# Counting edge keys: two of eight one-hot rows per group of four tiles written by ScalarE

### What is the reference?

```python
edge_index = jnp.stack([src, dst])           # 25,000 edges, node numbers below 50,000
h = relu(layernorm(x))
x = x + L0(h, edge_index, ...)               # attention: segment_sum over edge_index[0], twice
h = relu(layernorm(x))
x = x + L1(h, edge_index, ...)               # GCN: segment_sum over edge_index[1]
```

### What does the change do?

For tiles 1 and 3 of each group, VectorE writes only the low digit's row. ScalarE writes the high digit's row of both: it squares the difference of the digit and 0 to 255 for each of the two tiles into `apart`, then takes the rectifier of 1 minus that square for both tiles at once. ScalarE's squares wait for its last rectifier, its rectifier for its squares and for TensorE's use of the group before. TensorE waits for ScalarE too at tiles 1 and 3.

```diff
@@ -228,6 +228,7 @@
         below = sb("below", [P, P])
         earlier = sb("earlier", [P, ET * P])
         oh = sb("onehot", [P, 2 * ET, 2, DIG], BF16)
+        apart = sb("digit_apart", [P, 2, DIG])
         cnt = sb("cnt", [P, 2, 2, DIG])
         inc = sb("inc", [P, 2, 2, DIG])
         onesw = sb("onesw", [P, DIG])
@@ -273,6 +274,8 @@
         turned = sem("keys_turned")
         ke_ready = sem("ke_ready")
         oh_ready = sem("onehot_ready")
+        apart_ready = sem("digit_apart_ready")
+        oh_act = sem("onehot_by_act")
         oh_used = sem("onehot_used")
         cnt_ready = sem("cnt_ready")
         aux_ready = sem("aux_ready")
@@ -438,8 +441,8 @@
             dve.wait_ge(consts, 1)
             dve.tensor_scalar(npcol[:, :], pcol[:, :], -1.0, None, ALU.mult).then_inc(npcol_ready, 1)
 
-            def onehots(tile, j, l, ready):
-                for d in range(2):
+            def onehots(tile, j, l, ready, digits=2):
+                for d in range(2 - digits, 2):
                     o = dve.tensor_scalar(oh[:, j, d, :], iota[:, :], ke[:, 1 + d, l, bass.ds(tile, 1)], None, ALU.is_equal)
                 o.then_inc(ready, 1)
 
@@ -449,7 +452,7 @@
                     n = base_tile + j + l * NT
                     if not first:
                         need(dve, oh_used, n + 1 - ET)
-                    onehots(base_tile + j, j, l, oh_ready)
+                    onehots(base_tile + j, j, l, oh_ready, 2 - j % 2)
 
             for l in range(2):
                 count_tiles(0, l, l == 0)
@@ -532,6 +535,27 @@
             for kind in range(3):
                 act.wait_ge(turned, kind + 1)
                 nc.scalar.copy(ke[:, kind, :, :].rearrange("p l t -> p (l t)"), hist[kind][:, 0:2 * NT]).then_inc(ke_ready, 1)
+            act.wait_ge(ke_ready, 3)
+            act.wait_ge(consts, 1)
+
+            def count_share(base_tile, l, first):
+                n = base_tile + l * NT
+                need(act, oh_act, n)
+                for j in (1, 3):
+                    nc.scalar.activation(apart[:, j // 2, :], iota[:, :], ACT.Square, scale=-1.0,
+                                         bias=ke[:, 1, l, bass.ds(base_tile + j, 1)]).then_inc(apart_ready, ET // 2)
+                if not first:
+                    need(act, oh_used, n)
+                need(act, apart_ready, n + ET)
+                nc.scalar.activation(oh[:, 1:ET:2, 0, :], apart[:, :, :], ACT.Relu, bias=c["ones"][:, 0:1],
+                                     scale=-1.0).then_inc(oh_act, ET)
+
+            for l in range(2):
+                count_share(0, l, l == 0)
+                with act.Fori(ET, NT - 2 * ET + 1, ET) as i:
+                    count_share(i, l, False)
+                count_share(NT - ET, l, False)
+
             act.wait_ge(aux_root, 1)
             nc.scalar.activation(aux[:, 1, :, :], aux[:, 1, :, :], ACT.Sqrt).then_inc(aux_root, 1)
 
@@ -577,6 +601,8 @@
                 for j in range(ET):
                     n = base_tile + j + l * NT
                     need(pe, oh_ready, n + 1)
+                    if j % 2:
+                        need(pe, oh_act, n - j + ET)
                     for h in range(2):
                         o = pe.matmul(hist[2 * l + h][:, 0:DIG], oh[:, j, 0, h * P:(h + 1) * P], oh[:, j, 1, :],
                                       start=first and j == 0, stop=last and j == ET - 1)
```

### What did one profiled run look like?

The page is one execution under the profiler, slowest core; times in us unless marked ns, Lnnn a source line. Parts: engine busy times, 40 slices in busy tenths (PEclk is TensorE's granted clock), DMA queues, the critical chain, the costliest instruction groups (busy, mean ns, idle before and its releaser), DMA issues. The chain is left out here.

```text
span 4635.7 us, 81798 instructions
## 1 busy us (share of the span) xinstructions
PE 3710.8 (80%) x17865; PEld 2866.7 (62%) x17865; DVE 3422.5 (74%) x12813; ACT 2583.3 (56%) x7452; POOL 2609.2 (56%) x3390
## 2 busy tenths in 40 slices
PE   7888177877777767777774888888799996999997
PEld 2366166766666656555553666667577774776665
DVE  7999299999999965555553777778589994665655
ACT  0155177777777753232221455556599994655554
POOL 0077455555555547777775777777300005777775
PEclk9999599999999986666665899999899997999999
DMA  1033477777777754444443443334266664333342
GB/s 32 19 99 101 52 242 232 230 232 236 227 231 239 227 157 130 127 129 125 129 127 91 112 114 111 113 111 118 71 205 215 214 214 122 100 109 112 114 116 79
DMA packets 529978, 668.27 MB, mean 144 GB/s; under 512 B 132902, under 2 KB 391760, under 8 KB 529736
## 3 DMA queue, kind: packets, MB, share of 16 engines
q1 hardware_dynamic: 435656, 436.67, 31.3%
q0 software_dynamic: 94080, 229.20, 17.0%
HBM read 330.69 MB, written 356.05 MB: 148 GB/s over the span
## 5 line engine op out<-in xcount | busy, mean ns | idle before, releaser
L1976 POOL DMA_INDIRECT g_src_rows<-x_rows,g_gather_idx x196 | 191.7, 978 | 577.0 <-DMA g_gather_idx<-lists 512.0
L1344 POOL DMA_INDIRECT dst_rows<-embed,gather_idx x392 | 390.2, 995 | 153.4 <-issue 118.9
L1344 POOL DMA_INDIRECT src_rows<-embed,gather_idx x392 | 380.3, 970 | 119.5 <-issue 117.3
L1547 ACT COPY carry<-ps_a 32x136 f32<-32x136 f32 x392 | 103.9, 265 | 591.2 <-PE ps_a L1646 581.7
L1095 PE MATMUL ps_x<-w2c,e1T 128*128 128x256 f32 (+1 forms) x782 | 223.7, 427 | 246.4 <-DVE x L929 245.8
L1058 PE MATMUL ps_hth<-r,rw 128*128 128x256 f32 x1564 | 376.0, 392 | 0.4 <-ACT rw L991 0.4
L1858 PE MATMUL n_ps_z<-n_wsum,n_hT 128*128 128x256 f32 x1564 | 359.8, 380 | 0.0
L1058 PEld LDWEIGHTS ps_hth<-r,rw 128*128 128x128 f32 x1564 | 312.0, 200 | 48.9 <-ACT rw L991 1.2
L1095 PEld LDWEIGHTS ps_x<-w2c,e1T 128*128 128x128 f32 (+1 forms) x782 | 151.1, 207 | 289.9 <-issue 268.1
L1644 PE MATMUL ps_a<-vals,same_src 128*128 128x136 f32 x784 | 220.1, 369 | 125.0 <-ACT carry L1547 123.1
L1858 PEld LDWEIGHTS n_ps_z<-n_wsum,n_hT 128*128 128x128 f32 x1564 | 287.4, 190 | 34.1 <-DVE n_hT L1779 0.2
(11 more groups left out here) (249 smaller groups left out, 11279.0 us busy)
## 6 DMA issues: line engine op xcount, KB each, us to landing
embed<-xt SPq DMA_DIRECT2D x260, 396.0 KB
embed<-e SPq DMA_DIRECT2D x260, 198.0 KB
x_rows<-x SPq DMA_DIRECT2D x130, 396.0 KB, 4.4
n_x_in<-x_rows SPq DMA_DIRECT2D x130, 396.0 KB
xt<-in_x_dram SPq DMA_DIRECT2D x130, 384.0 KB
out_dram<-n_o_sb SPq DMA_DIRECT2D x130, 384.0 KB
keys<-sorted_key_rows SPq DMA_DIRECT2D x98, 256.0 KB, 3.5
krow<-key_rows SPq DMA_DIRECT2D x49, 256.0 KB
```

The costliest lines, as they stand in the source:

```text
L1344: pool.indirect_dma_start(tile[:, slot, j, :], None, source[:, :], bass.IndirectOffsetOnAxis(idx[:, islot, kind, j:j + 1], 0)).then_inc(lo ...
```

### What were the times without the change?

| | us |
|---|---|
| median of 3 runs | 4655.63 (4637.26 to 4656.06) |
| profiled execution: its own time | 4637.36 |
| profiled execution: span | 4635.7 |
| busy in the span: PE, DVE, ACT, POOL | 3710.8, 3422.5, 2583.3, 2609.2 |
| stretch 35 to 195 us, the counting: busy PE, DVE, ACT, POOL | 151.24, 158.93, 0.00, 0.00 |

### What was expected?

VectorE bounds the counting at 1.62 us a group; after the change ScalarE does, at 1.70 us of chain plus 0.1 for registers and waits, 1.80 us. So 98 x 0.18 = 17 us are lost: 4672 us, range 4642 to 4698.

### Did it help?

The kernel now needs 0.64% more time.

The changed kernel takes 4686.72 us, the median of 11 runs (4667.77 to 4702.7). The kernel before took 4656.06 us in 11 runs beside them (4637.26 to 4667.0). The ratio is 1.0064 with a 95% interval of 1.0046 to 1.0082, so the kernel is slower by 21 to 38 us.

What follows compares the result with a forecast made beforehand.

Steps and rivals of the forecast that it cites:

- VectorE was the bound: In the counting, before the change: VectorE busy 159.0 us, idle 0.9 us, 1.62 us for a group of eight one-hots.
- ScalarE becomes the bound: In the counting, after the change: ScalarE's serial chain takes 1.80 us for a group instead of 1.62, VectorE idle a third.
- The durations: ScalarE's instructions in a group of the counting: two squares of 256 take 0.93 us, the rectifier of 512 takes 0.71 us.
- The hand-overs: ScalarE's waits for itself in each counting group: 2 x 0.03 us, plus 0.1 us for the loop's registers and waits.
- the 17 predicted: Loss in the counting from ScalarE's longer groups: 98 x 0.18 = 17 us.
- The second loop: In the counting, the rectifier waits for TensorE's use of the group before: about 0.95 us, plus 0.71 and two hand-overs.
- the strongest way to the other side: In the counting, ScalarE takes only overlapped starts: a group about 1.40 us, gain 22 us, kernel 4634 us.
- The 40 us: Gain in the counting were VectorE still the bound, with six one-hots at 1.22 us a group: 98 x 0.41 us.
- The largest chance, 0.55: Whole kernel: chance 0.55 that its time stays within 0.5% of the kernel before.
- the 0.38 beside it: Whole kernel: chance 0.38 that it becomes slower by over 0.5%.

### Why was the prediction right in direction and short in size?

**The main cause.** The kernel became slower because ScalarE's chain for a group of four tiles, 1.855 us, is longer than the eight one-hots that VectorE wrote before, 1.63 us. The counting ended 24.1 us later, and that is most of the 31 us that the kernel lost.

**VectorE was the bound.** The prediction said that VectorE wrote the eight one-hots of a group in 1.62 us, hardly ever idle, and that nothing ran beside this stage. That was right. The last counting matmul started at 195.4 us before and at 219.5 us after, and the work behind it shifted with it (1524.8 and 1525.9 us from there to the attention layers).

**ScalarE becomes the bound.** The prediction said that two squares, a wait, a rectifier and another wait make a chain that is longer than the time that VectorE took. The runs show it. With the change a group takes 1.855 us, and ScalarE is busy 88% of the time while VectorE stands idle for 48.1 us of the stage, a quarter of it (a third was predicted). With two buffers for the squares, so that they no longer wait for the last rectifier, a group fell to 1.79 us. With only two places for the finished rows it stayed at 1.85 us. With one row given to ScalarE instead of two, its chain fits under VectorE's: a group took 1.50 us on the mean of the stage, less than the 1.63 us before the change, and the stage ended 12.5 us sooner than before (the whole kernel's ratio to the one before was then 0.9993, 0.9975 to 1.0012).

**The durations.** Squares of 256 were put at 0.93 us for two and measured 0.91; the rectifier of 512 was put at 0.71 us and measured 0.72. The page "ScalarE: Activation LUTs" of the Trainium skill, section What ACT_TABLE_LOAD costs, gives 280 ns + 0.833 ns for each element for an activation with a bias column, an estimate of 493 and 706 ns by its figures. The trace agrees within 3%: 500 and 721 ns.

**The hand-overs: the term that was too small.** The prediction took 2 x 0.03 us for ScalarE's two waits for itself, from the gap between a square and its rectifier in the ranking stage, and 0.1 us more for registers and the loop: 0.16 us in all. They measured 0.09 to 0.10 us between squares and rectifier and 0.13 us between rectifier and squares, 0.22 to 0.23 us. The chain came to 1.855 us instead of 1.80. That is 98 x 0.055 = 5 us. The first groups, of 2.41 us each, add some more: there the rectifier also waited for TensorE, 4.5 us in all, and with two places for the rows, which takes that wait away, the stage ended 4.1 us sooner. The prediction had no term for them. The counting lost 24.1 us in place of the 17 predicted.

**The second loop.** The prediction said that TensorE's release, which the rectifier also waits for, makes a loop that is about as long. That was right: with the squares' wait removed, a group fell only to 1.79 us, and TensorE's release ended the 0.26 us of idle time before each rectifier. With both waits removed a group took 1.61 us.

**The gain that did not come.** The prediction priced the strongest way to the other side at 1.40 us for a group, if ScalarE's work overlapped freely. With both waits removed ScalarE still needed 1.61 us, 0.10 us of it between its squares and their rectifier, so that way was not open with two rows on ScalarE. The 40 us that VectorE's six one-hots would have given are out of reach for the same reason.

**The time.** 4672 us was predicted as the likeliest and 4686.72 measured, inside the range. The largest chance, 0.55, stood on a change within 0.5%, and the kernel became slower by 0.64%; the 0.38 beside it was the right one. The predicted 17 us and the measured 31 us (21 to 38 by the interval) differ by 7 us in the counting. Some 7 us more are not accounted for. For this kernel alone they lie within the interval; but the kernel with both waits removed came out 15 us (6 to 23) above what its counting gives, and the one with one row 9 us (1 to 18), so a cost of some us outside the counting stays open. The single traces do not settle it: the attention layers took 1611.6 us in one execution of the kernel before and 1634.1 us in another, and TensorE's granted clock in their second half was 0.96 of full speed in the first and 0.93 in the second.

### What carries over to other kernels?

Work moved off the busiest engine shortens the stage only if the new engine's whole chain for a round, with its waits for itself and not only its instructions, is shorter than what the old engine took before. Here 1.63 us of a chain without waits on VectorE was traded for 1.855 us on ScalarE. Where two loops are nearly as long, price both: a second buffer on one of them gave 0.07 us of the 0.24 us that both together gave, and on the other nothing. Before a difference between two single traces is explained, compare the stages that the change does not touch, with their granted clock, and take a second trace of each.

### What did the runs show of the hardware?

A wait of ScalarE for its own last activation cost 0.03 us in the ranking stage and 0.09 to 0.13 us in the counting, where the instruction after the wait takes its bias column at a position held in a register, or where two waits stand in front of one instruction. ScalarE's sequencer shows 188 register operations of 46 ns at the squares' line in the changed kernel. Whether these, the second wait or something else makes the difference was not tried.

TensorE's granted clock stayed at 1.00, the level of 2.4 GHz, while its busy share in the counting fell from 96% to 59% (stretch 90 to 120 us). In the second half of the attention layers it differed from one execution to the next: 58 us at the level of 1.2 GHz with a stretch of 713.9 us, 119 us of it with one of 742.7 us. There each us at the lower level cost about half a us of kernel time, and this is nearly all by which two executions of one kernel differed in that stretch.

VectorE's one-hots took 281 ns beside an idle ScalarE and 283 ns beside a busy one, so a busy ScalarE hardly slows them. A rectifier that writes its 512 elements as bf16 in two separate pieces took 721 ns, as long as a square that writes 512 f32 in one (722 ns, the median in the ranking stage of the kernel before).
